# Moving the stores of the attention output from the SyncE queue to the GpSimd queue

## The edit

The two stores of s per chunk leave SyncE's instruction stream and are issued by GpSimd's, with the same wait and the same semaphore behind them. GpSimd had nothing to do in the attention stage. In the first half of the feed-forward layer ScalarE additionally waits, before it overwrites the block `F_ZP` in chunk 1 and later, until the store of the chunk before has ended.

```diff
--- before.py
+++ after.py
@@ -288,11 +288,6 @@
                         .rearrange("r (h e) -> r h e", e=65)[:, :, 0:64],
                         in_=v_sc[c, sub].rearrange("p (h e) -> p h e", e=64)
                     ).then_inc(a2_ld[sl], 16)
-                for ts_ in range(2):
-                    sync.wait_ge(a2_sev, 2 * c + ts_ + 1)
-                    inst = sync.dma_start(out=s_sc[2 * c + ts_],
-                                          in_=ar(A2_S[sl] + ts_ * 1024, 1024))
-                    inst.then_inc(a2_sst[sl], 16)
             sync.wait_ge(a2_sst[0], 16 * 8 if MP >= 2 else 0)
             sync.wait_ge(a2_sst[1], 16 * 8 if MP >= 2 else 0)
             sync.nop().then_inc(phb[1], 1)
@@ -341,6 +336,12 @@
             gpsimd.dma_start(out=out, in_=x_in).then_inc(x2o, 16)
             gpsimd.engine_nop().then_inc(phb[0], 1)
             gpsimd.wait_ge(phb[0], PHB)
+            for c in range(8 if MP >= 2 else 0):
+                for ts_ in range(2):
+                    gpsimd.wait_ge(a2_sev, 2 * c + ts_ + 1)
+                    gpsimd.dma_start(out=s_sc[2 * c + ts_],
+                                     in_=ar(A2_S[c % 2] + ts_ * 1024, 1024)
+                                     ).then_inc(a2_sst[c % 2], 16)
             gpsimd.engine_nop().then_inc(phb[1], 1)
             gpsimd.wait_ge(phb[1], PHB if MP >= 2 else 1)
             for fi in range(max(0, MP - 2)):
@@ -737,6 +738,8 @@
                     if fi == 0:
                         for s_ in range(2):
                             scalar.wait_ge(f_zmm[0], 2 * c + s_ + 1)
+                            if s_ == 0 and c >= 1:
+                                scalar.wait_ge(f_st[0], 16 * c)
                             scalar.activation(
                                 ar(F_ZP + s_ * 1024, 1024),
                                 PS[:, (4 + 2 * s_) * 512:(4 + 2 * s_) * 512 + 1024],
```

## What the kernel has to compute

```python
def _phi(x):
    return jax.nn.softplus(x) + 1e-6
...
# attention: q, k, v = x @ W.T, split in 16 heads of 64; qf = _phi(q), kf = _phi(k)
def step(carry, inp):
    kv, z = carry
    qt, kt, vt = inp
    kv = kv + jnp.einsum('bhd,bhe->bhde', kt, vt)
    z = z + kt
    num = jnp.einsum('bhd,bhde->bhe', qt, kv)
    den = jnp.einsum('bhd,bhd->bh', qt, z) + EPS
    return ((kv, z), num / den[..., None])
...
# FFN: LayerNorm, dequantised fc1 (1024 x 4096), silu, dequantised fc2, residual + 0.5 * z
...
xn = _layernorm(x, axis=-1)
s = _L0_attn_ref(xn, L0_attn_Wq, L0_attn_Wk, L0_attn_Wv, L0_attn_Wo)
g = _silu(_L0_ffn_ref(xn, L0_ffn_ln_gamma, ...))
x = x + s * g
```

## Where the time went without the edit

| | |
|---|---|
| median of 3 runs | 3901.65 us |
| profiled execution | 3898.69 us, span of its slowest core 3897.2 us |
| cores | spans 3871.8 to 3897.2 us, granted clock 0.798 to 0.802 |
| PE busy | 2815.7 us (72%) |
| chain that ended last | PE 67%, DVE 13%, DMA 10%, of it WA<-v_sc 3% |
| stores of 512 KB, issue to landing | s_sc<-AR from the SyncE queue 2.8 us; out<-AR from the GpSimd queue 5.5 us |

### Profiler output for the unedited kernel

The page is one execution under the profiler, slowest core; times in us unless marked ns, Lnnn a source line. Parts: engine busy times, 40 slices in busy tenths (PEclk is TensorE's granted clock), DMA queues, the critical chain, the costliest instruction groups (busy, mean ns, idle before and its releaser), DMA issues.

```text
span 3897.2 us, 41088 instructions; the slowest of 8 cores (3871.8 to 3897.2 us)
## 1 busy us (share of the span) xinstructions
PE 2815.7 (72%) x17088; PEld 1982.1 (51%) x17088; DVE 1020.9 (26%) x1422; ACT 444.3 (11%) x817; POOL 208.3 (5%) x120
## 2 busy tenths in 40 slices
PE   1588887767776877687317777777891288888887
PEld 1466555555554655465205555555560165656555
DVE  2722223313111211121372111111116522222221
ACT  0022222110000000000001111111110011111111
POOL 0000000000000000000000000000000122222222
PEclk9988888886656666666558888888995699999998
DMA  8211111030222022202451000000006511111111
GB/s 175 81 52 47 54 44 65 33 87 27 42 40 43 6 39 43 43 6 41 143 184 38 22 22 22 22 22 22 22 1 220 179 44 44 44 35 41 33 34 33
DMA packets 91686, 214.11 MB, mean 55 GB/s; under 512 B 37488, under 2 KB 54128, under 8 KB 85232
## 3 DMA queue, kind: packets, MB, share of 16 engines
q1 hardware_dynamic: 70192, 109.24, 9.6%
q0 software_dynamic: 9792, 51.91, 5.3%
q10 hardware_dynamic: 11520, 50.34, 4.3%
HBM read 161.14 MB, written 58.72 MB: 56 GB/s over the span
## 4 chain that ended last, share of the span: by engine, by line
PE 67%; DVE 13%; DMA 10%; issue 3%; DVEq 2%; another core or an unknown queue 2%; ACT 1%; SPq 1%; POOLq 0%; ACTq 0%; POOL 0%
PE PS L144 17%; PE PS L145 17%; PE PS L146 17%; DVE AR L167 7%; PE PS L929 3%; PE PS L880 3%; DMA WA<-v_sc 3%; DMA AR<-fc2q 2%; DMA AR<-fc1q 2%; DVEq L168 2%; DVE WA L167 2%; PE PS L923 2%; PE PS L920 2%; DVE stats L167 1%
## 5 line engine op out<-in xcount | busy, mean ns | idle before, releaser
L144 PE MATMUL PS<-AR,WA 128*128 128x256 bf16 x3072 | 859.9, 280 | 45.3 <-DVE AR L601 30.9
L145 PE MATMUL PS<-AR,WA 128*128 128x256 bf16 x3072 | 859.6, 280 | 0.0
L146 PE MATMUL PS<-AR,WA 128*128 128x256 bf16 x3072 | 858.4, 279 | 0.0
L144 PE MATMUL PS<-WA,AR 128*128 128x512 bf16 x1536 | 596.6, 388 | 184.6 <-DVE AR L619 148.7
L145 PE MATMUL PS<-WA,AR 128*128 128x512 bf16 x1536 | 595.4, 388 | 0.0
L146 PE MATMUL PS<-WA,AR 128*128 128x512 bf16 x1536 | 593.6, 386 | 0.0
L619 DVE TENSOR_TENSOR AR<-YTMP,AR 128x256 bf16<-128x256 f32 x256 | 144.9, 567 | 1168.8 <-ACT AR L732 1168.4
L144 PEld LDWEIGHTS PS<-AR,WA 128*128 128x128 bf16 x3072 | 307.6, 100 | 121.1 <-issue 54.5
L145 PEld LDWEIGHTS PS<-AR,WA 128*128 128x128 bf16 x3072 | 307.3, 100 | 66.6 <-issue 0.3
L144 PEld LDWEIGHTS PS<-WA,AR 128*128 128x128 bf16 x1536 | 152.3, 99 | 353.3 <-issue 206.0
L146 PEld LDWEIGHTS PS<-AR,WA 128*128 128x128 bf16 x3072 | 307.9, 100 | 43.8
(11 more groups left out here) (80 smaller groups left out, 2430.9 us busy)
## 6 DMA issues: line engine op xcount, KB each, us to landing
AR<-x_in SPq DMA_DIRECT2D x24, 1024.0 KB, 7.2
AR<-s ACTq DMA_DIRECT2D x16, 1024.0 KB, 6.6
AR<-fc1q POOLq DMA_DIRECT2D x16, 1024.0 KB, 8.9
AR<-fc2q POOLq DMA_DIRECT2D x32, 512.0 KB, 5.5
AR<-s ACTq DMA_DIRECT2D x32, 512.0 KB, 4.8
qf_sc<-AR SPq DMA_DIRECT2D x8, 1024.0 KB, 3.9
kf_sc<-AR SPq DMA_DIRECT2D x8, 1024.0 KB, 3.8
v_sc<-AR SPq DMA_DIRECT2D x8, 1024.0 KB, 5.0
```

The costliest lines, as they stand in the source:

```text
L144: tensor.matmul(out, lh, rh, start=start, stop=False)
L145: tensor.matmul(out, lh, rl, start=False, stop=False)
L146: return tensor.matmul(out, ll, rh, start=False, stop=stop)
```

## Measured

The edit saved 3.5% of the run time.

The changed kernel takes 3769.44 us (median of 10 runs); the kernel before took 3902.13 us in the same comparison (median of 10). The ratio is 0.9654, 95% interval 0.9636 to 0.9671. The profiled execution's slowest core has a span of 3759.5 us.

The account below looks back on a forecast made before the run. Attention stage bound by next-chunk loads queued behind SyncE's eviction wait, idling TensorE 20.20 us at seven boundaries. Terms -131 - 17 + 10 + 3 = -135 us gave 3767 us, 8 times in 10 between 3740 and 3792.

Parts of the forecast that it names:

- The first and largest: Attention chunk boundaries: TensorE's 20.20 us idle time shrinks to about 1.5 us at seven boundaries, saving 131 us.
- the second and third: Attention stage: higher granted clock after each boundary saves 17 us; Wo loads slowed by chunk 1's loads cost 10 us.
- the fourth, the later last store: End of the attention stage: last store of s, from a queue landing such stores in 5.5 us, costs 3 us.
- The gap: Between attention chunks: TensorE's 20.20 us wait for loads shrinks to the eviction's 1.5 us, saving 131 us over seven boundaries.
- The clock: Start of attention chunks: clock stays high about 4 us after dense matmuls, saving 2.5 us per boundary, 17 us.
- The Wo loads: Before attention chunk 0: chunk 1's loads slow two more serial Wo loads, 12 us less overlap, costing 10 us.
- The last store: End of the attention stage: 2.77 us before, now from a queue landing such stores in 5.5 us, costing 3 us.
- ScalarE's new wait: First feed-forward half: the wait falls a hundred us after its store has landed, costing nothing.
- The rival that the forecast named: Feed-forward stages: granted clock 7% lower takes back 135 us, ending at 3905 us; within 0.3% given 0.02, slower 0.01.

## Afterwards

### Why the prediction was right

Main cause: the move of the two stores took SyncE's wait for ScalarE's eviction out from in front of the next chunk's loads. Six loads of 512 KB that began only when a chunk had ended, and left TensorE idle for about 20 us at each of seven boundaries (142.3 us on core 6, 137.9 us in the mean of the eight cores), now run during the chunk before. The change brought the kernel from 3902.13 to 3769.44 us, a ratio of 0.9654 (0.9636 to 0.9671). With the stores left on SyncE and only placed behind the next chunk's loads it took 3766.57 us, ratio 0.9648; with the stores on GpSimd but the wait left in SyncE's stream it took the time of before, 3902.7 us, ratio 1.0007 (0.9979 to 1.0035). So it is the order of one engine's instructions and not the queue that the stores use. The section "Issuing engines are not separate DMA queues" of the Trainium skill's page "DMA: Bandwidth & Descriptors" says that transfers end up on the same 16 DMA engines whichever engine starts them, and that issuing from several saves only the time to issue. The runs agree that the queue itself is worth nothing here (3769.44 us with the stores on GpSimd, 3766.57 us with them on SyncE in the other order). But moving the stores also moved a wait of the issuing engine, and that was worth about 18 us at each boundary.

The prediction gave 3767 us as a sum of four terms. The first and largest was sized within 3 us, and the second and third came by the mechanism that was forecast but smaller; of the fourth, the later last store, nearly nothing came. That the sum lies within 3 us of the measured time is in part luck: 8 us of gain too many stand against 4.5 us of cost too many and 2.7 us that the rest of the chunks gained and no term had. The measured sizes are means over the eight cores of the profiled executions.

- The gap. Forecast: 20.20 us shrink to about 1.5 us, 131 us in all. Measured: 1.42 us are left at each boundary, ended by the eviction; the seven gaps of a core fell from 137.9 to 9.9 us, so 128.0 us (132.4 us on core 6, which the forecast went by and whose gaps were the longest). The 1.5 us was a rounding up: the times that the forecast names, the last matmul's end and the eviction's end at 1764.17 us, lie 1.17 us apart, and TensorE starts another 0.26 us behind the eviction.
- The clock. Forecast: 17 us, 2.5 us at each boundary, because the chunk's first float32 work would follow dense matmuls that had run at 2.4 GHz. The mechanism was right: on core 6 the 32 transposes at the start of a chunk were through in 2.91 us where they had taken 3.96 us, and the granted clock was 0.93 in the first 4 us, then 0.50. The stretch from the first transpose to the state matmuls fell there from 24.55 us (1653.56 to 1678.11) to 22.89 us (1647.05 to 1669.94), so 1.66 us per boundary; over the seven boundaries it is 12.0 us in the mean of the cores. The gap and this stretch together make 140.0 of the 142.7 us that the eight chunks lost. That the clock is the cause of these 12.0 us is read from the trace; no run tried it by itself, but with the stores on GpSimd and the gap kept the stretch stayed at its old length of 24.5 us.
- The Wo loads. Forecast: +10 us, since the loads of chunk 1 now run beside the loads of Wo, each of which TensorE waits for; it counted two more loads as slow as the one of 9.64 us. Measured: the stretch grew from 55.1 to 63.3 us, +8.2 us; on core 6 one more load was that slow (10.70 us) and the fourth took 4.84 us. With the loads of chunk 1 held until Wo was transposed the stretch was 55.9 us, and the kernel took 3758.78 us.
- The last store. Forecast: +3 us, from 5.5 us for the stores of the output on the same queue. Measured: +0.3 us. The stores of the output were not the rows to go by: they add to what lies in memory (`accum_op`), while the plain stores of s from GpSimd landed in 4.0 us at the median, and the last one held the chain for 2.89 us, against 2.77 us before. That the adding is what makes the others slower was not tried.
- ScalarE's new wait. Forecast: nothing. With it alone two executions took 3898.16 and 3903.47 us, inside what the kernel before takes.
- The rival that the forecast named, a lower clock in the feed-forward stages that takes all back, did not come: they took 1992.5 us before and 1993.3 us after.

### What to carry to other kernels

Double buffers do not prefetch by themselves: read the issuing engine's stream from top to bottom, and where a load stands behind a wait for the current step's output, the second buffer is idle and the load is on the path. The cure is the order, on the same engine or on an idle one; what it is worth is the idle time that the trace puts down to the load, less what still ends that wait, plus whatever the clock gives. Then ask what the freed loads run into at their new time: here the earliest of them slowed a serial chain of weight loads by 8.2 us, and a single wait took 7.4 us of that stretch back.

### What the runs showed of the hardware

TensorE was at 1.2 GHz for the whole first part of a chunk though it was hardly idle there (busy for 26.35 of 26.50 us). The windows of the kernel before, core 6 (busy us of PE, PEld, DVE, ACT, POOL, then clock, DMA share, GB/s): the idle gap, the transposes and scores, and what follows:

```profile
1639.00:1653.50 14.50, 0.00 (x0) 0.00 (x0) 0.00 (x0) 0.00 (x0) 0.00 (x0) 0.50 1.12 190
1653.50:1680.00 26.50, 26.35 (x114) 23.02 (x115) 11.69 (x20) 0.00 (x0) 0.00 (x0) 0.50 0.01 2
1680.00:1690.00 10.00, 10.00 (x81) 8.82 (x79) 1.36 (x3) 0.00 (x0) 0.00 (x0) 0.84 0.00 0
```

Removing the gap did not change that: after the change the clock fell to 0.50 within 4 us of these float32 transposes and score matmuls, which work on 64 rows, and stayed at 0.50 from 1651 to 1672 us with TensorE busy for 21.00 of 21.00 us. In both kernels it rose next during the matmuls on 128 rows that update the state (0.84 in the 10 us from 1680 us before, 0.83 in the 10.5 us from 1672 us after). The Trainium skill's page "TensorE: Matmul & The Clock Gate", Part 1, says that an idle TensorE is granted 1.2 GHz and one that is kept busy 2.4 GHz. The trace agrees for the idle gap (0.50) and not for the score matmuls, which fill nearly all of 1651 to 1672 us, and the measurement decides: a chunk that starts without a gap gained 1.66 us, and not half of its first 25 us.
